# FFN deviation as a power on GpSimd, a shorter seed of the reciprocal roots, and a later split of the first weights

## The diff under test

Three parts. The FFN's inverse deviation is computed on POOL, as `fvar ** -0.5` on a column, and POOL also makes the diagonal; both stand in POOL's queue ahead of the fold of the squares of tile g+2, and DVE keeps only the addition of epsilon. The reciprocal root on DVE takes its seed by one instruction (shift, then exclusive or) in place of two, with constants that absorb the seed's scale; a call has eight operations instead of nine, and the seventh and eighth slots of the pass become one. The low halves of layer 0's weights (three POOL instructions) are taken behind the wait for all unit keys instead of ahead of it.

```diff
-RSQRT_MAGIC = 0x5F3759DF
-THIRD_A = 0.375 ** 0.5
-THIRD_B = -1.25 / THIRD_A
-RSQRT_OPS = 9
-COLUMN_SCALE = -27 / 1024
-FFN_RSQRT_OPS = 7
+SEED_BITS = 0x3FFFFFFF
+SEED_SCALE = 2.0 ** 62.4375
+THIRD_A = 2.0 ** 100, (0.375 * SEED_SCALE ** 5) ** 0.5 / 2.0 ** 100
+THIRD_B = -1.2515 * SEED_SCALE ** 3 / (0.375 * SEED_SCALE ** 5) ** 0.5
+THIRD_C = 1.8765 * SEED_SCALE
+RSQRT_OPS = 8
...
+            pool.memset(exponent[:, :], -0.5).then_inc(cleared, 1)
...
+            def ffn_inv_deviation(g):
+                pool.wait_ge(f_dev, g + 1)
+                pool.tensor_tensor(frs[:, :], fvar[:, :], exponent[:, :], ALU.pow).then_inc(f_inv, 1)
+                pool.wait_ge(f_inv, g + 1)
+                pool.tensor_scalar(fdiag[:, :], ident, frs[:, :], None, ALU.mult).then_inc(f_diag, 1)
...
             tables(0)
+            pool.wait_ge(k_unit, GROUPS)
             for j in range(PARTS):
                 weights_low(0, j)
-
-            pool.wait_ge(k_unit, GROUPS)
             pool.memset(kT[:, :, :, :], 0.0).then_inc(cleared, 1)
...
                 else:
+                    if g >= 2:
+                        ffn_inv_deviation(g - 2)
                     fold_squares(g)
                     add_halves(g, 0)
...
+            for g in (G - 2, G - 1):
+                ffn_inv_deviation(g)
...
-            def halved_exponent(y, s, a):
-                yield lambda: v.tensor_scalar(a.bitcast(I32), s.bitcast(I32), 1, None, ALU.arith_shift_right)
-                yield lambda: v.tensor_scalar(y.bitcast(I32), a.bitcast(I32), -1.0, float(RSQRT_MAGIC), ALU.mult, ALU.add)
             def rsqrt(y, s, a, b):
-                yield from halved_exponent(y, s, a)
-                yield lambda: v.scalar_tensor_tensor(a, y, THIRD_A, y, ALU.mult, ALU.mult)
-                yield lambda: v.tensor_tensor(a, a, s, ALU.mult)
+                yield lambda: v.tensor_scalar(y.bitcast(I32), s.bitcast(I32), 1, SEED_BITS, ALU.arith_shift_right, ALU.bitwise_xor)
+                yield lambda: v.scalar_tensor_tensor(a, y, THIRD_A[0], y, ALU.mult, ALU.mult)
+                yield lambda: v.scalar_tensor_tensor(a, a, THIRD_A[1], s, ALU.mult, ALU.mult)
                 yield lambda: v.scalar_tensor_tensor(b, a, THIRD_B, a, ALU.add, ALU.mult)
-                yield lambda: v.scalar_tensor_tensor(y, b, 1.875, y, ALU.add, ALU.mult)
+                yield lambda: v.scalar_tensor_tensor(y, b, THIRD_C, y, ALU.add, ALU.mult)
...
-            def ffn_deviations(g, steps):
...
+            def ffn_variances(g):
+                v.wait_ge(f_var, g + 1)
+                v.tensor_scalar(fvar[:, :], ps[:, Y2_BANK, VAR_COL:VAR_COL + 1], LN_EPS, None, ALU.add).then_inc(f_dev, 1)
...
-                    inv_norms(g + 1, (7, 8))
+                    inv_norms(g + 1, (7,))
...
                 if this:
-                    ffn_deviations(g, range(6))
+                    ffn_variances(g)
                 if following:
                     row_max(g + 1, 0)
-                if this:
-                    ffn_deviations(g, (6, 7))
                 if following:
                     row_max(g + 1, 1)
-                if this:
-                    ffn_deviations(g, (8,))
                 if following:
                     shift_by_max(g + 1)
```

More of the change, by code:

```diff
@@ L151, in program @@
         fxn, fsq, fdiag = (sb(n, [P, P]) for n in ("fxn", "fsq", "fdiag"))
-        fvar, frs, fra, frb = (sb(n, [P, 1]) for n in ("fvar", "frs", "fra", "frb"))
+        fvar, frs, exponent = (sb(n, [P, 1]) for n in ("fvar", "frs", "exponent"))
         yout = sb("yout", [P, OUT_TILES, D])
@@ L212, in program @@
         o_trans, o_evac, y_done, x_added = sem("o_trans"), sem("o_evac"), sem("y_done"), sem("x_added")
-        f_cen, f_sq, f_cp, f_var, f_link, f_diag, f_bc, f_xn = (
-            sem(n) for n in ("f_cen", "f_sq", "f_cp", "f_var", "f_link", "f_diag", "f_bc", "f_xn"))
+        f_cen, f_sq, f_cp, f_var, f_dev, f_inv, f_diag, f_bc, f_xn = (
+            sem(n) for n in ("f_cen", "f_sq", "f_cp", "f_var", "f_dev", "f_inv", "f_diag", "f_bc", "f_xn"))
         f_bsum, f_bias, f_gate, f_a, f_gelu, f_ag, f_y, f_x = (
@@ L459, in _ @@
             act.wait_ge(x3h_trans, 1)
-            act.wait_ge(cleared, 5)
+            act.wait_ge(cleared, 6)
             for half in range(2):
@@ L807, in _ @@
             pe.wait_ge(masks_ready, 3)
-            pe.wait_ge(cleared, 5)
+            pe.wait_ge(cleared, 6)
             for g in range(-2, G + 1):
@@ L881, in rsqrt @@
                 yield lambda: v.scalar_tensor_tensor(y, a, 1.5, y, ALU.add, ALU.mult)
[L883 to L890, removed]
             def statistics(src, first):
@@ L1166, in _ @@
             v.wait_ge(x_edge, 1)
-            v.wait_ge(cleared, 5)
+            v.wait_ge(cleared, 6)
             for g in (0, 1):
```

## The program it belongs to

```python
# first part: unit quaternions of the keys
knorm = jnp.linalg.norm(keys, axis=-1, keepdims=True)
keys = keys / jnp.maximum(knorm, NORM_EPS)
...
# each of the six layers: unit q and k per head
def l2norm(t):
    return t / jnp.maximum(jnp.linalg.norm(t, axis=-1, keepdims=True), 1e-12)
...
def ffn_layer(x, g, bln, W1, b1, W2, b2):
    mu = x.mean(-1, keepdims=True)
    var = ((x - mu) ** 2).mean(-1, keepdims=True)
    xn = (x - mu) / jnp.sqrt(var + 1e-05) * g + bln
    hg = xn @ W1 + b1
    a, gate = jnp.split(hg, 2, -1)
    return a * jax.nn.gelu(gate, approximate=False) @ W2 + b2
```

## The kernel as it stood

| | before |
|---|---|
| time, median of 3 runs | 539.05 us (538.57 to 539.17) |
| the profiled execution's own time | 537.95 us |
| its span on the slowest core | 535.8 us |
| PE busy | 413.6 us (77%) |
| DVE busy | 402.0 us (75%) |
| ACT busy | 323.2 us (60%) |
| POOL busy | 297.1 us (55%) |
| chain that ended last | DVE 41%, PE 25%, ACT 19%, issue 10% |

### Its profile

One profiled execution on the slowest core, in us unless ns is written; L12 is line 12 of the kernel. 1 busy time (PEld: TensorE's weight loads), 2 busy tenths in 40 slices (PEclk: granted clock), 3 DMA queues, 4 the chain that ended last, 5 costly groups with the idle time before them and its releaser, 6 DMA issues.

```text
span 535.8 us, 12304 instructions; the slowest of 8 cores (532.7 to 535.8 us)
## 1 busy us (share of the span) xinstructions
PE 413.6 (77%) x4595; PEld 338.5 (63%) x4595; DVE 402.0 (75%) x1014; ACT 323.2 (60%) x592; POOL 297.1 (55%) x186
## 2 busy tenths in 40 slices
PE   2643426379889899898898898897988988988784
PEld 2532314258677678677777776785776776777663
DVE  4689854684887977978868868879779788688544
ACT  2540013365685686776876866866867757758540
POOL 3087102556665657676566856676765966465300
PEclk9775755797999999999999999999999999999985
DMA  6910005414244233554244543336431641341300
GB/s 168 275 52 0 1 0 181 134 53 106 77 122 99 76 105 80 160 129 109 81 119 107 172 120 83 117 80 184 135 80 43 164 114 42 80 103 57 80 1 15
DMA packets 24057, 52.28 MB, mean 98 GB/s; under 512 B 2720, under 2 KB 6816, under 8 KB 24000
## 3 DMA queue, kind: packets, MB, share of 16 engines
q1 hardware_dynamic: 24000, 51.51, 36.0%
HBM read 40.69 MB, written 10.81 MB: 96 GB/s over the span
## 4 chain that ended last, share of the span: by engine, by line
DVE 41%; PE 25%; ACT 19%; issue 10%; DMA 2%; POOL 1%; SPq 1%; DVEq 1%; ACTq 0%
PE ps L675 8%; PE ps L747 7%; DVE tr L1044 5%; ACT kT L492 4%; DVE pr L1072 4%; DVE mx L1066 4%; ACT L496 4%; PE ps L648 4%; ACT pr L500 4%; DVE od L1086 2%; ACT sq L471 2%; DVE fg L1142 2%; DVE rn L870 2%; DMA tr<-in_x 2%; PE ps L766 2%
## 5 line engine op out<-in xcount | busy, mean ns | idle before, releaser
L1044 DVE TENSOR_TENSOR tr<-ps,tabl 128x1024 f32<-128x1024 f32 x80 | 95.9, 1219 | 75.9 <-ACT sq L471 75.9
L357 POOL TENSOR_TENSOR u<-tr 128x512 f32<-128x512 f32 x80 | 100.0, 1272 | 61.2 <-DVE tr L1044 61.1
L370 POOL TENSOR_TENSOR u<-u,rn 128x1024 f32<-128x1024 f32 x40 | 75.3, 1903 | 58.4 <-DVE rn L881 58.4
L363 POOL TENSOR_TENSOR sq<-sq 128x1024 f32<-128x1024 f32 x20 | 47.6, 2378 | 58.0 <-ACT sq L471 57.9
L648 PE MATMUL ps<-whi,xs 128*128 128x512 f32 x240 | 78.1, 408 | 0.0
L648 PE MATMUL ps<-wlo,xs 128*128 128x512 f32 x120 | 57.8, 482 | 19.3 <-issue 12.4
L511 ACT ACTIVATE od<-ps 128x512 f32<-128x512 f32 x40 | 23.9, 598 | 80.0 <-PE ps L675 80.0
L492 ACT ACTIVATE kT<-ps 64x512 f32<-64x512 f32 x80 | 47.3, 591 | 15.1 <-PE ps L675 14.1
L648 PEld LDWEIGHTS ps<-whi,xs 128*128 128x128 f32 x240 | 47.4, 197 | 7.0
L471 ACT ACTIVATE sq<-ps 128x512 f32<-128x512 f32 x80 | 45.9, 598 | 9.8 <-PE ps L648 8.1
L731 PE MATMUL ps<-vf,pT 128*32 128x128 f32 x1280 | 43.0, 275 | 10.1 <-ACT pT L505 10.1
(11 more groups left out here) (178 smaller groups left out, 846.0 us busy)
## 6 DMA issues: line engine op xcount, KB each, us to landing
vf<-v_scratch SPq DMA_DIRECT2D x80, 256.0 KB, 5.4
v_scratch<-vs SPq DMA_DIRECT2D x20, 512.0 KB, 2.6
wraw<-in_wqkv SPq DMA_DIRECT2D x18, 512.0 KB, 4.6
wo<-in_wo SPq DMA_DIRECT2D x6, 512.0 KB, 7.0
w<-in_w SPq DMA_DIRECT2D x6, 341.0 KB, 7.6
w<-in_w SPq DMA_DIRECT2D x6, 192.0 KB, 6.9
tr<-in_x SPq DMA_DIRECT2D x3, 256.0 KB, 9.5
scl<-in_scl SPq DMA_DIRECT2D x1, 768.0 KB, 13.0
```

The lines of the kernel that those rows point to most:

```text
L357: pool.tensor_tensor(uh[:, j, :, :, lo], th[:, j, :, 0, :, lo], th[:, j, :, 1, :, hi], ALU.add).then_inc(added, 1)
L363: pool.tensor_tensor(sh[:, :, 0, :], sh[:, :, 0, :], sh[:, :, 1, :], ALU.add).then_inc(folded, 1)
L370: pool.tensor_tensor(x, x, rn[:, g % 2, j * H:(j + 1) * H].unsqueeze(2).broadcast_to([P, H, DH]), ALU.mult).then_inc(done, 1)
L1044: v.tensor_tensor(tr[:, c, :, :].rearrange("p s (h d) -> p s h d", d=DH), q, cs, ALU.mult).then_inc(rotated, 1)
```

## On the chip

Faster: a run takes 3.3% less time than it did.

The kernel with the change takes 521.25 us against 538.81 us, both medians of four runs: a ratio of 0.9672, 95% interval 0.9653 to 0.9691, so 17.6 us less. The forecast was 514 us, 25 us less.

The account below looks back on a forecast made before the run. DVE was taken as the largest share of the chain that ended last. 539 - 21 (loop) - 6 (first part) = 512 us, forecast as 514 us because other engines will end some waits first; range 503 to 526 us.

Parts of the forecast that it names:

- The wait that ends earlier: Loop, second row maximum: without the column operations shifted scores come 1.0 us earlier, and the exponential can use 0.79 us.
- The place on POOL: Loop, POOL idle 2.94 us before the fold of the squares: power and diagonal fit if about a microsecond.
- The seed: Loop, second seed operation (0.54 us) dropped: 0.3 us gained a pass, the rest a wait for POOL that passes on.
- The first part: Before the loop: four slowed DVE operations gain 8 us, some 3 us given back, seed about 1 us; net 6 us.
- The way to the other side: Loop: power takes some 4 us on POOL, diagonal and fold 2 us late, about 555 us; chance of slower 0.10.

## Looking back

### Why the prediction was right in direction and too high in gain

The time of 521.25 us is faster, as forecast, and inside the range of 503 to 526 us; the gain is 17.6 us where 25 us was the likeliest. The main cause of the gain is the column of seven operations that left VectorE's chain between the variance and the shifted scores: with the deviation put back on VectorE alone, eleven of 13 passes in the middle of the loop take 0.50 to 0.53 us longer, of 0.63 us that the whole change gains in a pass (20.21 us instead of 20.84 us).

*The wait that ends earlier.* The prediction said that the shifted scores come 1.0 us earlier and the exponential behind them 0.79 us, since ScalarE stood idle for no longer. The shifted scores came 0.90 us earlier (2.17 us behind the variance in place of 3.07 us) and the exponential 0.89 us (3.43 in place of 4.32 us). This step held.

*The place on POOL.* The prediction said that POOL's idle time of 2.94 us ahead of the fold of the squares holds a power and a diagonal of about a microsecond, so that all 0.79 us is kept. The size was right (0.57 and 0.61 us, 1.24 us with the gaps), the place wasn't: this is the step that failed. The idle time ends 0.68 us behind the start of the operation that makes the variance, and the work can only start when the variance is there. So the fold began 0.79 us later, VectorE waited 0.29 us for it at the square sums (its first operation on the fold), and these kept 0.52 us of the 0.89. That is what a pass shows: the move alone gave 0.50 us a pass with the old seed (20.84 to 20.35 us) and 0.51 us with the new one. With the power left out, and all else as changed, the square sums came 0.38 us earlier, a pass took 19.82 us and the kernel 513.86 us: the power's place cost 0.39 us a pass, 7 us. What the move kept and what the power's place cost make 0.90 us, the whole of the exponential's 0.89.

*The seed.* The prediction took 0.3 us of the 0.54 us operation as gained and the rest as a wait for POOL that passes on. The mechanism was right, the size too high: with the two-operation seed put back a pass took 20.35 us, 0.14 us more, made up of 0.22 us in eight of 13 passes and about nothing in the others. With the new seed but the old deviation, too, seven of the 13 passes were 0.21 to 0.23 us shorter than before the change. The next operation on the 32 columns takes the same 0.54 us, and in three kernels it ends within 0.05 us of the end of POOL's additions.

*The first part.* The prediction had 8 us gained in the unit keys and 3 us given back; against a kernel with the low weights put back early, the row sums, which follow the unit keys, start 6.8 us earlier, 3.7 us are given back from there to the first tile, and 3.1 us are left. Of the four slow operations that were counted, one stands beside POOL's table product, which did not move (it still takes 2.58 us), so that three of about 2 us were gained. The dropped seed operation gave 0.8 us in this part, where 1 us was counted.

*Summed up.* The prediction's own sum was 19 passes of 1.1 us and 6 us, 27 us less; 514 us stood 2 us above it, on the reason that other engines will end some waits first. Measured: 0.63 us a pass in the middle of the loop (13.3 us over the 19 passes with the ends) and 4.3 us. Of the 9 us that are missing, the power's place accounts for 7 us, the seed for 3 us and the first part for 2 us; the exponential, and the passes at the ends, gave some 3 us more than counted. The way to the other side, a power of 4 us, did not come: each of the 20 takes 0.57 us.

### What to carry to other kernels

Idle time on a helping engine is room only from the moment at which the new work's input exists; count from that input to the next instruction in the engine's queue, and follow what that instruction releases. An operation whose length ends at another engine's instruction holds a wait, and dropping it hands part of that wait on: here 0.54 us dropped were worth 0.22 us in most passes and nothing in some. And before a block of GpSimd work is moved, list the SBUF-only VectorE operations at the new place, for they can pay what the old neighbours paid: 2 us each for the row sums and a gate here.

### What the runs showed of the hardware

A `tensor_tensor` power on a 128x1 column took 0.57 to 0.58 us on GpSimd in all 20 passes; a 128x128 product with a column took 0.61 us there and 0.28 us on VectorE.

Some VectorE operations beside a long GpSimd instruction stretched to about its length (2.4 us for one of the low weights, 2.2 us for the clearing), and others did not. Two successive scalings from SBUF to SBUF went from 0.60 to 4.82 us together beside the low weights, a product of two SBUF tensors from 0.29 to 2.47 us, and a 128x256 scaling from 0.28 to 2.25 us beside the clearing, while a product that reads PSUM and SBUF took 0.69 us and a reduction of one SBUF tensor 0.69 us beside the same weights, as they did without them.

The Trainium skill's page "GPSIMD Engine Reference", section "1. Specifications", says that GpSimd shares its SBUF interfaces with VectorE, with contention for instructions that have two SBUF inputs or run in a 2-port mode. The trace agrees with it in what is slowed (0.29 to 2.47 us for two SBUF inputs) and in what is not (0.69 us with PSUM); the scalings have one input, and no row names the mode in which they run. The length of the wait, up to a whole GpSimd instruction of 2.4 us, is from the runs.
